# A decoder layer: first projections in six banks, two layer norms on GpSimd, expert ranks in two halves

## What was changed

There are three parts. The six projections of the first pair go to banks 7, 5, 0 and 6, 4, 3 with no wait between them, and the copies on VectorE read from there. The three operations of the layer norm of self batches 14 and 15 go to GpSimd; VectorE takes the statistics of their rows later, at steps 4 and 11 of the first cross batch, and the variances at step 12 instead of 10. The logits of batches 8 to 15 go to bank 5, and VectorE ranks batches 0 to 7 as soon as theirs are made, and then the others; the exponentials wait for the eleventh step of the routing instead of the third.

```diff
+        def v_first(half):
+            return bank[3 if half else 0][:, 0:2 * S]
...
             def lone_keys(b, first):
-                pool.wait_ge(k_ready, b.i * 2 + 2)
+                if not first:
+                    pool.wait_ge(k_ready, b.i * 2 + 2)
                 for j in range(NHG):
+                    if first and j % 2 == 0:
+                        pool.wait_ge(k_ready, j // 2 + 1)
...
+            def self_norm(b):
+                row, x_row = (x[:, at(b.n), :].rearrange("s b d -> s (b d)") for x in (RES, X))
...
+                pool.wait_ge(ln_rstd, counts_[2])
+                pool.tensor_scalar(row, row, mv1[:, 0:1], rstd1[:], ALU.subtract, ALU.mult).then_inc(norm_step, 1)
+                pool.wait_ge(norm_step, counts_[0])
+                pool.tensor_tensor(row, row, lng_row[:], ALU.mult).then_inc(norm_step, 1)
+                pool.wait_ge(norm_step, counts_[1])
+                pool.tensor_tensor(x_row, x_row, row, ALU.add).then_inc(norm_step, 1)
...
             root_res(s14)
+            self_norm(s14)
             add_xbo(Batch(0, 0))
             split_keys(Batch(0, 1), False)
             split_queries(Batch(0, 1))
-            root_res(Batch(B // 2 - 1, 1))
+            root_res(s15)
+            self_norm(s15)
             add_xbo(Batch(0, 1))
...
-            act.wait_ge(route, 3)
+            act.wait_ge(route, 11)
             act.activation(ex[:], ex[:], ACT.Exp).then_inc(route_exp, 1)
...
             for half in range(2):
-                if half:
-                    pe.wait_ge(vT_ready, 1)
-                proj_qe(0, half)
-                proj_k(0, half)
-                proj_v(0, half)
+                project(w_self["qe"], half * 2, 2, 0, bank[7 - half]).then_inc(qe_proj, 1)
+                project(w_self["ke"], half * 2, 2, 0, bank[5 - half]).then_inc(k_proj, 1)
+                project(w_self["v"], half, 1, 0, v_first(half)).then_inc(v_proj, 1)
...
-                        mm = pe.matmul(bank[2][0:S, b * E:(b + 1) * E], turned[u][...],
+                        mm = pe.matmul(bank[2 if b < B // 2 else 5][0:S, b * E:(b + 1) * E], turned[u][...],
                                        w_gate[:, c, :], start=(c == 0), stop=(c == DC - 1))
...
+            def norm_stats(b):
+                dve.wait_ge(x_in[0], 16)
+                dve.wait_ge(norm_step, b.n * 3 + 3)
+                row_stats(X, b.n)
...
                         if n == 0:
                             take_xv(b, 2, True)
-                            self_norm(s15.prev())
+                        if n == 4:
+                            norm_stats(s15.prev())
                         if n == 2:
                             self_att(s15)
                         if n == 6:
                             self_res(s15)
-                        if n == 9:
-                            self_norm(s15)
-                        if n == 10:
+                        if n == 11:
+                            norm_stats(s15)
+                        if n == 12:
                             variances(EARLY, B)
...
+            for h in range(2):
+                n, some = B // 2, slice(h * B // 2, (h + 1) * B // 2)
+                for u in range(2):
+                    dve.wait_ge(lg_done[u], B // 4 + (h + 1) * B // 8)
+                logits = bank[5 if h else 2][0:S, h * n * E:(h + 1) * n * E].rearrange("s (b e) -> s b e", b=n)
+                step(dve.tensor_tensor(lg[:, some], logits, b_gate[:]..., ALU.add))
+                step(dve.tensor_reduce(top[:, some], lg[:, some], AX.X, ALU.max))
+                step(dve.tensor_tensor(ex[:, some], lg[:, some], over_e(top[:, some], n), ALU.subtract))
...
+                step(dve.tensor_tensor(tie[:, some], other, own, ALU.is_equal))
+                step(dve.tensor_tensor(ties, ties, order8[:, 0]..., ALU.mult))
+                step(dve.tensor_tensor(cmp[:, some], other, own, ALU.is_gt))
+                step(dve.tensor_tensor(cmp[:, some], cmp[:, some], tie[:, some], ALU.add))
+                step(dve.tensor_reduce(rank[:, some], cmp[:, some], AX.X, ALU.add))
```

More of the change, by code:

```diff
@@ L498, in mix_store @@
                 pool.tensor_tensor(vm[u][:, :, 0:1], mix1[:, :, 0:1], mix2[:, :, HD - 1:], ALU.add).then_inc(vm_ready[u], 1)
+            def self_norm(b):
+                row, x_row = (x[:, at(b.n), :].rearrange("s b d -> s (b d)") for x in (RES, X))
+                counts_ = [b.n * 3 + 1, b.n * 3 + 2, b.n + 1]
+                for n in counts_:
+                    if not isinstance(n, int):
+                        pool.compute_val(n)
+                pool.wait_ge(consts, 12)
+                pool.wait_ge(ln_rstd, counts_[2])
[4 more added lines that the diff above has]
+                pool.tensor_tensor(x_row, x_row, row, ALU.add).then_inc(norm_step, 1)
             def root_res(b):
@@ L836, in _, with project @@
             first_products(B // 2 - 1)
-            def project(w, lo, chunks, i):
+            def project(w, lo, chunks, i, where=bank[7]):
                 for c in range(chunks):
                     for kk in range(DC):
-                        m = pe.matmul(bank[7][:, c * 2 * S:(c + 1) * 2 * S], w[:, kk, (lo + c) * P:(lo + c + 1) * P],
+                        m = pe.matmul(where[:, c * 2 * S:(c + 1) * 2 * S], w[:, kk, (lo + c) * P:(lo + c + 1) * P],
                                       hsT_all[:, kk, bass.ds(i * (2 * S), 2 * S)], start=(kk == 0), stop=(kk == DC - 1))
@@ L1179, in gate_pair @@
                     for c in range(DC):
-                        mm = pe.matmul(bank[2][0:S, b * E:(b + 1) * E], turned[u][:, (k * DC + c) * S:(k * DC + c + 1) * S],
+                        mm = pe.matmul(bank[2 if b < B // 2 else 5][0:S, b * E:(b + 1) * E], turned[u][:, (k * DC + c) * S:(k * DC + c + 1) * S],
                                        w_gate[:, c, :], start=(c == 0), stop=(c == DC - 1))
@@ L1310, in xbiased, with biased @@
                 return dve.tensor_tensor(to, chunks(src), bias[:].unsqueeze(2).broadcast_to([P, DC, S]), ALU.add)
-            def biased(to, bias, n):
-                return dve.tensor_tensor(to, bank[7][:, 0:n * 2 * S].rearrange("p (c s) -> p c s", c=n),
+            def biased(to, bias, n, where=bank[7]):
+                return dve.tensor_tensor(to, where[:, 0:n * 2 * S].rearrange("p (c s) -> p c s", c=n),
                                          bias.unsqueeze(2).broadcast_to([P, n, 2 * S]), ALU.add)
@@ L1321, in take_qe @@
                     dve.wait_ge(s_done[1], (i * 2 + half - 2) * 2)
-                biased(qeT[w][:, half * 2:half * 2 + 2, :], b_self["qe"][:, half * 2:half * 2 + 2], 2).then_inc(qe_ready, 1)
+                biased(qeT[w][:, half * 2:half * 2 + 2, :], b_self["qe"][:, half * 2:half * 2 + 2], 2,
+                       bank[7 - half] if i == 0 and first else bank[7]).then_inc(qe_ready, 1)
             def take_k(i, half, w, first):
@@ L1327, in take_k @@
                     dve.wait_ge(km_ready, (i * 2 + half - 2) * NHG)
-                biased(keT[w][:, half * 2:half * 2 + 2, :], b_self["ke"][:, half * 2:half * 2 + 2], 2).then_inc(k_ready, 1)
+                biased(keT[w][:, half * 2:half * 2 + 2, :], b_self["ke"][:, half * 2:half * 2 + 2], 2,
+                       bank[5 - half] if i == 0 and first else bank[7]).then_inc(k_ready, 1)
             def take_v(i, half, w, first):
@@ L1333, in take_v @@
                     dve.wait_ge(vs_proj[1], i - 1)
-                biased(vT[w][:, half:half + 1, :], b_self["v"][:, half:half + 1], 1).then_inc(vT_ready, 1)
+                biased(vT[w][:, half:half + 1, :], b_self["v"][:, half:half + 1], 1,
+                       v_first(half) if i == 0 and first else bank[7]).then_inc(vT_ready, 1)
             def take_vs(b):
@@ L1384, in self_res @@
                 dve.wait_ge(ln_stat, b.n + 1)
+                if isinstance(b.n, int) and b.n == B - 1:
+                    dve.wait_ge(norm_step, b.n * 3 - 2)
                 dve.bn_aggr(mv1[:], stat1[:]).then_inc(ln_mv, 1)
@@ L1569, in _ @@
             dve.wait_ge(consts, 12)
-            for u in range(2):
-                dve.wait_ge(lg_done[u], B // 2)
             steps = [0]
@@ L1578, in step @@
                 dve.wait_ge(route, steps[0])
[L1580 to L1594, removed]
@@ L1595, in _, with over_e @@
-            step(dve.tensor_reduce(rank[:], cmp[:], AX.X, ALU.add))
+            def over_e(x, n=B):
+                return x.unsqueeze(2).broadcast_to([S, n, E])
+            for h in range(2):
[3 more added lines that the diff above has]
+                logits = bank[5 if h else 2][0:S, h * n * E:(h + 1) * n * E].rearrange("s (b e) -> s b e", b=n)
+                step(dve.tensor_tensor(lg[:, some], logits, b_gate[:].unsqueeze(1).broadcast_to([S, n, E]), ALU.add))
+                step(dve.tensor_reduce(top[:, some], lg[:, some], AX.X, ALU.max))
+                step(dve.tensor_tensor(ex[:, some], lg[:, some], over_e(top[:, some], n), ALU.subtract))
```

(9 more changed lines are left out.)

## The computation

```python
x = x + _L0_attn_ref(_layernorm(x), ...)          # 16 heads, self attention, then its own layer norm
x = x + _L0_xattn_ref(_layernorm(x), ctx, ctx, ...)   # 16 heads over 375 context rows of 192
x = x + _L0_ffn_ref(_layernorm(x), ...)           # 8 experts, 2 for each row, 256 -> 1024 -> 256

# inside the self attention
attn = softmax(q k^T * SCALE + ENT * (eq ek^T * SCALE) * decay)
mixed = v + SUP * a * cos(p) * sup + SUP * a * sin(p) * roll(sup, 1)
res = hs + (attn @ mixed) @ Wo.T + bo
return (res - mu) * rsqrt(var + EPS) * ln_g + ln_b

# inside the expert layer
gate_logits = x @ gate_w + gate_b
topk_vals, topk_idx = top_k(gate_logits, 2)
comb = sum(onehot(topk_idx) * softmax(topk_vals)[..., None], axis=2)
y = sum_e comb[:, e] * (gelu(x @ w1[e] + b1[e]) @ w2[e] + b2[e])
```

## Where the time went without the edit

| | |
|---|---|
| median of three runs | 1015.35 us (1008.91 to 1018.47) |
| profiled execution | 1009.86 us |
| its span | 1008.0 us |
| mean granted TensorE clock | 0.927 |
| PE busy | 889.2 us (88%) |
| DVE busy | 554.8 us (55%) |
| ACT busy | 401.7 us (40%) |
| POOL busy | 372.6 us (37%) |

### Its profile

One profiled execution on the slowest core, in us unless ns is written; L12 is line 12 of the kernel. 1 busy time (PEld: TensorE's weight loads), 2 busy tenths in 40 slices (PEclk: granted clock), 3 DMA queues, 4 the chain that ended last, 5 costly groups with the idle time before them and its releaser, 6 DMA issues.

```text
span 1008.0 us, 21676 instructions
## 1 busy us (share of the span) xinstructions
PE 889.2 (88%) x6570; PEld 643.8 (64%) x6571; DVE 554.8 (55%) x1777; ACT 401.7 (40%) x949; POOL 372.6 (37%) x548
## 2 busy tenths in 40 slices
PE   2889999899789999899999999675799999999995
PEld 2767666666556666566666666465466677766674
DVE  4167888788674577667677777447122222222221
ACT  1155455554533455445555555420122223232221
POOL 2055545554733142222343222100244444444442
PEclk9989999999885699999999999955799999999998
DMA  9100000000063355556445564199244444444442
GB/s 225 29 1 2 2 1 0 0 2 2 29 125 76 88 114 124 114 112 133 101 112 123 126 135 97 56 367 376 88 115 127 114 112 114 109 111 129 114 115 42
DMA packets 72303, 99.79 MB, mean 99 GB/s; under 512 B 23096, under 2 KB 59464, under 8 KB 72232
## 3 DMA queue, kind: packets, MB, share of 16 engines
q1 hardware_dynamic: 63680, 88.18, 32.1%
q0 software_dynamic: 6720, 9.18, 5.5%
q10 hardware_dynamic: 1856, 1.84, 0.5%
HBM read 78.67 MB, written 20.49 MB: 98 GB/s over the span
## 4 chain that ended last, share of the span: by engine, by line
PE 56%; DVE 15%; issue 8%; POOL 5%; DMA 5%; ACT 5%; SPq 3%; POOLq 0%; DVEq 0%; ACTq 0%
PE banks L1219 11%; PE banks L1238 11%; PE banks L1001 4%; PE banks L1011 4%; PE banks L843 3%; PE banks L1230 3%; ACT big L654 3%; DMA big<-in_ctxT 2%; PE banks L1056 2%; PE banks L1024 2%; DVE big L1357 2%; DVE big L1478 2%; PE banks L876 2%; DVE big L1352 2%; PE banks L1044 2%
## 5 line engine op out<-in xcount | busy, mean ns | idle before, releaser
L1478 DVE TENSOR_REDUCE big<-banks 112x1 f32<-112x375 f32 x256 | 135.0, 543 | 61.3 <-PE banks L1024 61.1
L703 ACT ACTIVATE big<-banks 125x336 f32<-125x336 f32 x256 | 109.5, 453 | 66.5 <-PE banks L1044 64.9
L1219 PE MATMUL banks<-big,xT 128*128 x280 | 128.4, 602 | 1.1 <-DVE xT L1672 0.6
L1238 PE MATMUL banks<-big,work 128*128 x560 | 126.8, 379 | 0.8 <-ACT work L798 0.8
L1680 DVE TENSOR_TENSOR work<-banks,work 128x512 f32<-128x512 f32 x70 | 45.3, 686 | 141.9 <-DMA work<-in_b 131.8
L524 POOL TENSOR_TENSOR big<-big 128x375 f32<-128x375 f32 (+1 forms) x48 | 38.2, 796 | 207.2 <-ACT big L725 203.7
L1238 PEld LDWEIGHTS banks<-big,work 128*128 128x128 f32 x560 | 103.7, 190 | 14.2 <-issue 1.5
L793 ACT ACTIVATE work<-work 128x512 f32<-128x512 f32 x70 | 43.0, 630 | 169.1 <-DVE work L1680 169.1
L1024 PE MATMUL banks<-work,big 96*112 96x375 bf16 x256 | 91.3, 357 | 16.6 <-DVE big L1478 14.2
L654 ACT ACTIVATE big<-big 112x112 f32<-112x112 f32 x256 | 78.3, 376 | 65.5 <-DVE big L1357 65.5
L1044 PEld LDWEIGHTS banks<-big,work 108*125 108x125 bf16 x768 | 87.0, 146 | 19.0 <-issue 4.4
(11 more groups left out here) (187 smaller groups left out, 1545.5 us busy)
## 6 DMA issues: line engine op xcount, KB each, us to landing
work<-in_b SPq DMA_DIRECT2D x35, 640.0 KB, 3.7
work<-k_spread SPq DMA_DIRECT2D x192, 93.8 KB, 3.4
big<-in_w SPq DMA_DIRECT2D x16, 1024.0 KB, 13.3
k_spread<-big SPq DMA_DIRECT2D x32, 281.2 KB, 3.1
big<-q_spread SPq DMA_DIRECT2D x96, 56.0 KB, 2.8
big<-in_ctxT SPq DMA_DIRECT2D x16, 281.2 KB, 3.6
q_spread<-big SPq DMA_DIRECT2D x32, 84.0 KB, 2.0
X<-in_x SPq DMA_DIRECT2D x4, 448.0 KB, 6.1
```

The costliest lines, as they stand in the source:

```text
L703: act.activation(xprobT[n % 8][:], bank[2 + n % 2][0:KBS, 0:KB * S], ACT.Exp, scale=SCALE).then_inc(xexp_done, 1)
L1219: m = pe.matmul(bank[2 + k][:, :], xT[j.u][:, c, :], w1[:, at(e), c, k * HALF:(k + 1) * HALF].rearrange("p e f -> p (e f)"), start=(c == 0 ...
L1238: m = pe.matmul(bank[6 + j.u][:, 0:D], hidT[j.u][:, f, :], w2[:, at(e), f, :].rearrange("p e d -> p (e d)"), start=(f == 0), stop=(f == FC ...
L1478: dve.tensor_reduce(nmax_x[:, n:n + 1], bank[n % 2][0:S, 0:KV], AX.X, ALU.max, negate=True).then_inc(xmax_done, 1)
```

## Timing with the edit

The edit saved 0.63% of the run time.

Over twenty executions of each, the median went from 1010.9 us (1001.5 to 1021.35) to 1002.12 us (997.6 to 1009.32). The ratio is 0.9937, with a 95% interval of 0.9907 to 0.9966. Of 1010.9 us that is a gain of 6.4 us, between 3.4 and 9.4. The ratio is taken over fast executions alone, those within 1.5% of the fastest of their kernel (16 of the twenty before and all twenty after), so it gives less than the 8.8 us between the medians.

A forecast was written before the change was run, and what follows sets the result against it. It took the start as bound by TensorE's waits for VectorE's copies, the transition by VectorE, routing by the wait for all logits; 3.4 + 1 + 3 = 7.4 us, from 1015.35 to about 1008, likeliest 1007.5, range 999 to 1013.

The forecast's parts named there:

- the start: First pair's six projections: with five more banks they run back to back, and all 3.4 us of idle time go.
- the ranks: Routing: half the operations move under the last four pairs' products, about 3.5 us go, at most 3 us are kept.
- the norms: Between self and cross attention: two layer norms moved from VectorE, which is busy 11.45 of 12.20 us, to GpSimd; 1 us.
- The other side: After the transition: shifted waits start another one-batch stretch at clock 0.50, 12 us come back, 1020 us; slower had chance 0.07.

## Afterwards

### Why the prediction was right in its sum and wrong in its terms

The forecast was 1007.5 us from 1015.35 us, a gain of 7.8 us and a change of less than 1%. Measured was a gain of 0.63%, 6.4 us of 1010.9 us, and a median of 1002.12 us. That the sum came out near is in part luck: the start was put 1.9 us too low, the ranks up to 3 us too high, and the 1 us for the norms isn't seen in the profile of the changed kernel. The twenty executions of before also had a median 4.45 us under the one of three that the forecast started from.

**The main cause of the gain is the start.** With the six first projections in six banks, TensorE makes them in 10.10 us without a wait, and the last projections of self attention come 203.2 to 203.4 us after the first in the three traced kernels that have this part, against 208.3 to 208.8 us in the four that lack it. (The seven are the two kernels, the three with one part of the change each, and the two kernels again with 7 of the experts' 16 MB of weights left out.) That is 5.3 us of the 6.4. By whole times alone it could not be told: with the six banks alone the kernel took 0.9961 of the time before (0.9917 to 1.0006), and with the norms moved alone 0.9948 (0.9915 to 0.998).

**The start was put at 3.4 us and gives 5.3 us.** The mechanism was right, and the term was too small.

- The idle time ahead of five projections (0.79, three times 0.72 and 0.48 us, together 3.43 us) is gone as forecast.
- The forty products now take 10.10 us as one run, where the six separate groups took 3.33 + 3 x 1.78 + 2 x 1.02 = 10.71 us: 0.6 us more. (The two other kernels with six banks took 10.23 and 9.31 us.)
- The other 1.3 us lie behind the first scores, where the prediction looked for nothing. From the first scores to the first product that needs ScalarE's exponentials it took 60.10 - 53.48 = 6.62 us before and 54.20 - 48.86 = 5.34 us after. In the windows before, the granted clock is 0.50, the 1.2 GHz level, from 53.4 to 59.4 us, over the scores (1.96 and 1.51 us) and the projections between them (3.35 us). After, it is 0.63 from 48.8 to 53.4 us, part of it at either level, and only the projections are slow (3.35 us); the scores took 1.14 and 1.03 us.

Such a loss can hide. In the kernel before with fewer weights, whose code is the same here, the clock was 1.00 in this stretch, and TensorE then stood waiting for ScalarE, so that the stretch took 60.11 - 54.77 = 5.34 us as well:

```profile
54.77 1.14 PE L876 MATMUL banks<-big 32*112 32x224 f32 x16 [2.41 <-POOL big L478]
55.84 1.78 PE L843 MATMUL banks<-big 128*128 128x224 f32 x8
57.61 1.01 PE L876 MATMUL banks<-big 32*112 32x224 f32 x8
60.11 0.60 PE L888 MATMUL banks<-ident,big 112*112 112x112 f32 x4 [1.49 <-ACT big L654]
```

In the changed kernel the slow projections only filled that wait. The kernel with fewer weights did not gain by its full clock here, since its second group of projections had taken 3.35 us instead of 1.78 and its first scores came 19.49 us after the first projection. From the first projection to the first scores of the second batch it is 31.95 to 32.49 us in the four kernels without the six banks and 26.80 to 27.01 us in the three with them. So the 5.3 us are shown, but no run isolates the 1.3 us in them: both kernels stand idle for 2.4 us ahead of the slow stretch, and why it falls and lasts differently isn't shown.

Windows of the kernel before (stretch, length, busy time and number of instructions of TensorE's matmuls, its weight loads, VectorE, ScalarE and GpSimd, then granted clock, DMA share, GB/s):

```profile
50.00:53.40 3.40, 0.87 (x6) 0.67 (x6) 2.33 (x7) 0.00 (x0) 1.25 (x3) 0.92 0.00 0
53.40:59.40 6.00, 5.92 (x28) 4.56 (x30) 3.51 (x19) 2.32 (x5) 5.84 (x11) 0.50 0.00 0
```

Windows of the changed kernel:

```profile
45.00:48.80 3.80, 0.97 (x7) 0.68 (x6) 2.58 (x8) 0.00 (x0) 1.27 (x3) 1.00 0.00 0
48.80:53.40 4.60, 4.54 (x26) 3.52 (x28) 2.97 (x19) 1.76 (x3) 4.44 (x9) 0.63 0.00 0
```

The Trainium skill advises the same in "Perfetto Trace Analysis", section "Optimizing Tensor Performance": independent groups of products should rotate through different PSUM banks, so that one group's evacuation overlaps the next group's products. The trace agrees: VectorE's copies, 0.62 us for the larger ones, now run under the products, all but the last.

**The layer norms on GpSimd were put at 1 us, which holds for this part alone and isn't seen in the changed kernel.** In the stretch of some 25 us from the first cross maximum to the seventeenth, with a granted clock of 0.76 to 0.77, moving the norms alone relieved VectorE of 2.5 us and made the stretch 0.9 us shorter (24.9 against 25.75 us). In the changed kernel the clock there was 0.65, and the stretch took 26.82 us; with the norms on VectorE and a clock of 0.63, in the kernel with the halved ranks alone, it took 26.93 us. GpSimd needs 1.23 + 0.72 + 0.72 = 2.67 us for a norm that VectorE did in 0.40 + 0.42 + 0.42 = 1.24 us; in the changed kernel it still sat idle for 5.23 and 3.33 us after its work on the two norms, so it has the room.

The whole kernel with the norms moved alone took 0.9948 of the time before (0.9915 to 0.998), some 5 us less, and had a higher mean clock (0.9332 against 0.9291). Fitted at equal clock the norms are worth 1.2 us with an uncertainty of 1.6. Whether the clock was chance or the norms' doing stays open: the mean was 0.9327 over the 32 executions of the two kernels with the moved norms and 0.9285 over 53 of three kernels without them.

**The ranks in halves were put at 3 us, and almost none of it is kept.** This is the step that failed. The routing itself is faster, by 2.85 us where the prediction had 3.5: the gather of the first tile's rows is issued 57.27 us after the last addition into X instead of 60.12 us. (A rank operation on half the batches takes 0.69 us, more than half of 1.23.) The first tile starts 63.57 us after that addition, against 63.35 us before. With the halved ranks alone it was 63.44 us, and the kernel took 0.9987 of the time before (0.9944 to 1.003). With the six banks alone and the norms alone, both ranking all batches at once, it was 64.36 and 63.80 us, so at most 0.9 us is kept. The prediction saw that the experts' weights keep the DMA engines full until 709.5 us and took that for the earliest start of the tile, 3 us ahead of the old one. It overlooked that the tile's own rows come through the same DMA engines. The gather before was issued just as the load ended and took 2.98 us; now it is issued 3 us ahead of that end and takes 6.02 us. The first tile starts 0.2 to 0.3 us after its rows have landed in both. By the windows of the changed kernel the DMA engines are full till 700 us, and the rows land at 703.00 us:

```profile
695.00:700.00 5.00, 0.10 (x1) 0.00 (x0) 0.53 (x3) 0.00 (x0) 2.42 (x4) 0.50 1.07 387
700.00:701.00 1.00, 0.00 (x0) 0.00 (x0) 0.00 (x0) 0.00 (x0) 0.21 (x1) 0.50 0.60 221
701.00:703.00 2.00, 0.00 (x0) 0.00 (x0) 0.00 (x0) 0.00 (x0) 0.00 (x0) 0.50 0.33 123
```

When 7 of the weights' 16 MB were left out of both kernels, the changed one started its first tile 60.48 us after the addition and the one before 63.33 us after it, with gathers of 2.99 and 2.97 us. So the 2.85 us are there, and the load takes them. The Trainium skill says in "DMA: Bandwidth & Descriptors", section "Issuing engines are not separate DMA queues", that transfers issued by ScalarE, SyncE or GpSimd run on the same 16 DMA engines and interleave. The trace agrees: the gather issued from GpSimd took twice as long when it met the load issued by SyncE.

**The other side was named rightly, and whether the change bears on it is open.** The prediction feared that the stretch of some 40 us at clock 0.50 in the first cross batches, worth 12 us, might come a second time, and allowed that the change might lift it. Neither needs the change: two kernels whose code is the same up to the end of attention differ by some 20 us in where this stretch ends. The kernel before:

```profile
300.00:320.00 20.00, 18.64 (x98) 11.68 (x97) 9.79 (x34) 6.95 (x16) 4.06 (x4) 0.50 0.46 100
320.00:340.00 20.00, 19.72 (x131) 13.78 (x130) 9.66 (x27) 7.23 (x16) 4.98 (x7) 0.50 0.51 114
...
244.00:649.00 405.00, 367.86 (x3510) 258.57 (x3507) 278.10 (x803) 203.44 (x486) 137.81 (x187) 0.92 0.45 100
```

The kernel before with fewer of the experts' weights, which are loaded only after attention:

```profile
300.00:320.00 20.00, 17.54 (x97) 11.08 (x97) 9.72 (x35) 7.02 (x16) 4.06 (x4) 0.56 0.44 100
320.00:340.00 20.00, 17.96 (x180) 13.22 (x182) 14.52 (x41) 8.82 (x22) 4.97 (x7) 0.93 0.53 114
...
244.00:643.00 399.00, 360.80 (x3509) 254.44 (x3507) 278.54 (x804) 202.47 (x486) 137.69 (x187) 0.94 0.46 102
```

The second regains its clock some 20 us sooner and is through this whole part in 398.84 us instead of 405.05 us. Over the seven traced kernels the stretch from the last projections of self attention to the last addition into X took 398.8 to 407.5 us, and those with the moved norms lie on both sides (401.48, 401.68 and 407.46 us). The stretch at 0.50 ended between 315 and 325 us in five of them, two with the moved norms and three without, and at some 342 us in the other two, one of each kind. The changed kernel's executions spread over 11.7 us, and those of before over 19.9 us, in the twenty of each. Whether the change narrows the spread stays open.

### What to carry to other kernels

A wait ahead of every product while its bank is being copied is worth at least its idle time, when nothing else is queued behind it, and free banks at the start of a kernel cost nothing. Before counting on an earlier start behind a bulk load, ask not only when the load has landed but through which DMA engines the small transfer goes that the start also needs: here it gained next to nothing by starting while the load was running. When the clock moves a stage by several microseconds from one execution to the next, compare intervals of the trace outside that stage instead of whole times. A fit at equal clock helps only where the change can't move the clock itself, and ask of a stretch at half clock whether it merely fills a wait for another engine, as it did here behind the first scores.

### What the runs showed of the hardware

- An indirect gather of 128 rows took 2.97 and 2.99 us from its issue when the lighter load of weights had ended, 2.98, 3.44 and 4.00 us when it was issued just as the full load ended, and 5.94 and 6.02 us when it was issued some 3 us before that end. In all five kernels with the full load it landed 2.7 to 4.2 us after the DMA engines had ceased to be full.
- On GpSimd a tensor-scalar operation on 112x256 float32, with its two scalars read from memory, took 1.23 us, and a tensor-tensor operation of the same size 0.72 us. On VectorE they took 0.40 and 0.42 us. The one with a single large input was the dearer one on GpSimd.
- Halving a rank operation from 112x1024 to 112x512 took it from 1.23 to 0.69 us, so two halves cost 0.15 us more than the whole.
- From the first cross maximum to the seventeenth, three kernels with the same code there took 25.7 us each at mean granted clocks of 0.72, 0.76 and 0.83, and a fourth 26.9 us at 0.63.
